# Decoder layer with a state-space mixer: the loads and weight splits ahead of the first group in another order

## The chip, the cores and the metric

One core of one Trainium2 chip. The metric is the device time of one execution in microseconds (us), as the median of several runs.

## The reference, cut to what matters

32 sequences of 128 tokens, model width 128. A state-space mixer, a cross attention and a top-4-of-16 expert layer, each followed by a layer norm:

```python
zxbcdt = einsum('bld,ed->ble', x, in_proj_w)        # z: 256, xBC: 512, dt: 4
xBC = silu(depthwise_conv(xBC, conv_w, 4 taps) + conv_b)
dt = softplus(dt + dt_bias);  A = -exp(A_log)
state = state * exp(A * dt) + (x_t * dt) B_t;  y_t = state C_t
y = (y + x_part * D) * silu(z);  y = y * rsqrt(mean(y * y) + eps) * norm_w
x = layernorm(x + y @ out_proj_w.T)
x = layernorm(x + softmax((x Wq + bq)(ctx Wk + bk).T) * norm_fact @ (ctx Wv + bv))
x = layernorm(x + sum over top 4 experts of w_e * (gelu(x w1_e + b1_e) w2_e + b2_e))
```

## The kernel before, in words

Each engine has its own list of instructions, written by hand, and engines wait for each other on counted semaphores. The work has four parts: a preparation, the groups, the expert steps, and a last sum with its norm. The change touches the preparation and the second pass of the groups.

**Groups.** The sequences go through in 8 groups of four. `group_loop` runs pass after pass; in each pass an engine works through its hand-written order (`LOADS` for SP, `PE_ORDER`, `ACT_ORDER`, `DVE_ORDER`, `POOL_ORDER`), in which each part has a lag: `("taps2", 0)` is work on this pass's group, `("res1", 1)` on the group before, `("split_x", -1)` on the next one. Parts whose group is out of range are left out, so the first pass holds only lags 0 and -1.

**Products in two halves.** The mixer's products are made of rounded high parts and remainders: `x_hi` and `x_lo` of a group's x, `conv_hi` and `conv_lo`, `z_hi` and `z_lo` of the weights, multiplied in three matmuls (`three`, L1465 to L1467). ScalarE makes the high part as a copy into the rounded type (`split_x` L723, L728, L731), VectorE subtracts (`x_low` L1023, L957, L960).

**Two ways to the convolution.** For the channel chunks 0 and 1 (`PLAIN`) the taps are multiplied into the weights: `conv_f` holds 4 taps x 512 columns, and `conv(c)` uses all taps. For the chunks 2 and 3 (`TAPPED`) `project(c)` uses only the last tap's place, into which the bare in_proj columns are copied (L951), and the taps are applied afterwards, by `first_tap` on ScalarE (L758) and `taps` on VectorE (L1049).

**Preparation by engine.** SP issues the loads one after another (L466 to L492): all sequences (`xT_all`, for the time step), conv_w, the first group's x, then the small weights, of which `dcol` takes four issues, and the bias b2. ScalarE's queue issues only in_w. TensorE waits for all of `xT_all` and in_w, makes the time step's projection for all 32 sequences (L1473), waits for the splits, and enters the groups with proj2. VectorE runs conv_f, the conv and z splits, the block of scaled small weights (L964 to L972), the time step chain (softplus and its products, L977 to L1011, into `dta`), the split of b2 into `b2_16` and `b2_lo` (L1016, L1018), `x_low` of the first group, then the groups: `group_dt` (L1031), which POOL's `adt` parts (L646) wait for, and the taps.

**Shared memory.** in_w, conv_wb, conv_f, z_half, xT_all, the time step's scratch, out_w, wv and bv lie in one arena that the groups' buffers take over. `arena_free` (L445) makes an engine wait until the projection, the splits, the time step chain and the nine scaled weights are done; ScalarE calls it ahead of its first first_tap, SP ahead of the first x_tok load in `load_x`, TensorE in its first turn_x. b2's stage and low part lie in the `rows` buffers, which `row_high` of the third pass writes first.

**First pass, in order.** TensorE: proj2, proj3, conv0, conv1, z0, seg0, seg1, z1, cb, seg2, turn_x, seg3, y0. ScalarE: first_tap2, first_tap3, split_x of group 1, silu0 (L746, L748), silu1, tap_tanh2, tap_tanh3, z_tanh, decay. z0 waits for silu0's tanh. SP: x_tok of group 0, the move of b2_lo, x and x_tok of group 1, ctx of group 0, x of group 2.

Of the kernel before, what the change touches and what calls it, by code (L numbers as in the profile page):

```python
# [25 lines left out]
F32 = mybir.dt.float32  # L26
# [10 lines left out]
P = 128  # L37
# [40 lines left out]
N_WEIGHTS = 20  # L78
# [6 lines left out]
def decoder_layer(nc, x, xT, ctxT, in_wT, conv_w, conv_wc, conv_b, norm_w, out_wT, dt_bias, a_log, d_param,  # L85
                  wq, bq, wk, bk, wv, bv, keysT, w1T, b1T, w2T, b2, rwT, rb, out):
    with ExitStack() as ctx:
# [97 lines left out]
        def take(*shape):  # L185
# [13 lines left out]
        conv_wb = take(TAPS, CONV)  # L199
        conv_f = take(TAPS, CONV)  # L200
# [139 lines left out]
            ("load_x", -1), ("load_ctx", 0), ("load_w1", 1), ("load_w2", 1))  # L340
# [104 lines left out]
        def arena_free(eng):  # L445

            eng.wait_ge(sem("dt_proj"), 1)
            eng.wait_ge(sem("masks_and_mixer"), 4)
            eng.wait_ge(sem("dt_done"), 14)
            eng.wait_ge(sem("masks_and_mixer"), 2)  # L450
            eng.wait_ge(sem("scaled"), N_SCALED)
# [10 lines left out]
        def _(sp):  # L462
            def load(dst, src, name="weights"):
                sp.dma_start(dst, src).then_inc(sem(name), 16)

            for q in range(4):  # L466
# [24 lines left out]
            load(b1_s[:, :, :], b1T)  # L491
            load(b2_stage, b2, "b2_loaded")  # L492
# [24 lines left out]

            load_x(0, 0)
            sp.wait_ge(sem("b2_split"), 2)
            load(b2_16[1:2, :, :].rearrange("p e d -> p (e d)"), b2_lo, "b2_moved")  # L520
            group_loop(sp, {"load_x": load_x, "load_w1": load_w(w1T, 0), "load_w2": load_w(w2T, 2), "load_ctx": load_ctx}, LOADS)
# [194 lines left out]
        def _(act):  # L716
            act.dma_start(in_w, in_wT).then_inc(sem("in_w_loaded"), 16)
# [16 lines left out]
            act.activation(a_exp[:, :], alog[:, :], ACT.Exp).then_inc(sem("dt_act"), 1)  # L734
# [105 lines left out]
            def row_high(c, p):  # L840

                wait(act, "x2", c + 1)
# [98 lines left out]
        def _(dve):  # L941
# [856 lines left out]
```

## Time and profile before

| | us |
|---|---|
| median of 3 runs | 589.92 (586.47 to 590.8) |
| the profiled execution | 586.79 |
| its span | 585.1 |
| PE, DVE, POOL, ACT busy | 489.0, 434.5, 384.8, 366.9 |

The profile is of one execution; its times are measured from the span's start. SPq and ACTq rows are the issues of DMAs. An idle time in square brackets is the engine's wait ahead of the row, and the arrow names what ended it.

### The profile page before, as it was taken

What the parts mean: (1) busy time and instruction counts of PE and PEld (TensorE: products, weight loads), DVE (VectorE), ACT (ScalarE), POOL (GpSimd) and SP (SyncE); (2) the same over time, 40 slices, a digit from 0 to 9 for tenths busy, and PEclk for the clock granted to TensorE, in tenths of its full rate; (3) what the DMA queues carried; (4) which work ended last, traced back from release to release, by engine and by line L of the source; (5) the groups of instructions that cost most, each with busy time, mean ns of one, the idle gap of its engine ahead of it and who ended that gap; (6) DMA issues with size and microseconds to landing.
All of it is one profiled execution on the core that took longest, in us unless ns stands there. A gap on an engine that the chain in (4) does not pass through costs nothing. (4 is left out here: it accounts for less than half of the span.)

```text
span 585.1 us, 15229 instructions
## 1 busy us (share of the span) xinstructions
PE 489.0 (84%) x4476; PEld 422.7 (72%) x4476; DVE 434.5 (74%) x1148; ACT 366.9 (63%) x857; POOL 384.8 (66%) x406
## 2 busy tenths in 40 slices
PE   2678998988899898989644889999998999996591
PEld 2657787877778687877533679899898998995230
DVE  1667789999898999998664797777677676765174
ACT  0434767677667767585534667787787787884044
POOL 6012423787888888787767777777777777777053
PEclk9999998999989998999755899999999999999597
DMA  8030203151332324141317566775566577573793
GB/s 283 19 84 1 66 29 109 33 166 38 106 91 87 113 90 119 38 128 43 122 47 145 138 111 106 165 167 138 113 159 154 97 153 171 81 193 132 291 334 93
DMA packets 97895, 69.55 MB, mean 119 GB/s; under 512 B 71770, under 2 KB 82658, under 8 KB 96673
## 3 DMA queue, kind: packets, MB, share of 16 engines
q1 hardware_dynamic: 83538, 47.02, 30.8%
q0 software_dynamic: 8768, 17.07, 10.9%
q10 hardware_dynamic: 5520, 4.59, 2.4%
q8 instruction: 38, 0.62, 0.5%
q14 instruction: 31, 0.25, 0.2%
HBM read 28.49 MB, written 23.35 MB: 89 GB/s over the span
## 5 line engine op out<-in xcount | busy, mean ns | idle before, releaser
L703 POOL DMA_INDIRECT parts_dram<-arena x144 | 155.4, 1079 | 46.0 <-issue 36.9
L685 POOL DMA_INDIRECT rows_dram<-rows,pos x128 | 134.1, 1047 | 44.8 <-issue 33.6
L904 ACT ACTIVATE arena<-bank,b_s 128x256 f32<-128x256 f32 (+1 forms) x320 | 124.3, 446 | 42.4 <-PE bank L1467 32.2
L1732 PE MATMUL bank<-w_all,arena 128*128 x512 | 97.8, 221 | 5.2 <-DVE arena L1381 3.7
L1733 PE MATMUL bank<-w_all,arena 128*128 x512 | 97.6, 221 | 0.0
L1734 PE MATMUL bank<-w_all,arena 128*128 x512 | 97.5, 221 | 0.0
L1398 DVE TENSOR_TENSOR arena<-bank,arena 128x256 f32<-128x256 f32 x72 | 30.6, 425 | 56.0 <-PE bank L1734 47.0
L1732 PEld LDWEIGHTS bank<-w_all,arena 128*128 128x128 f16 x512 | 50.4, 98 | 7.2 <-issue 6.2
L1733 PEld LDWEIGHTS bank<-w_all,arena 128*128 128x128 f16 x512 | 50.4, 98 | 1.6 <-issue 0.3
L646 POOL TENSOR_SCALAR_AFFINE_SELECT adt_hi<-dta_g 128x1024 fp32r<-128x1024 f32 x16 | 19.7, 1228 | 47.8 <-DVE dta_g L1031 32.8
L1734 PEld LDWEIGHTS bank<-w_all,arena 128*128 128x128 f16 x512 | 50.5, 99 | 0.0
L1381 DVE TENSOR_TENSOR arena<-arena 128x512 f16<-128x512 f32 x72 | 49.4, 686 | 0.3
L912 ACT ACTIVATE arena<-arena 128x512 f16<-128x512 f32 x72 | 45.4, 630 | 6.8
L1389 DVE TENSOR_TENSOR arena<-arena 128x512 f16<-128x512 f32 x72 | 49.1, 682 | 0.0
L654 POOL TENSOR_TENSOR var_e<-mv,eps 128x4 f32<-128x4 f32 x24 | 10.4, 434 | 53.2 <-DVE mv L1117 28.0
L1465 PE MATMUL bank<-x_lo,conv_hi 128*128 128x512 f32 x80 | 34.7, 434 | 9.4 <-DVE x_lo L1023 9.4
L1049 DVE SCALAR_TENSOR_TENSOR arena<-bank,tap_half,arena 128x508 f32<-128x508 f32 (+2 forms) x48 | 34.8, 740 | 5.5 <-ACT arena L758 4.3
L1465 PE MATMUL bank<-xT_g,w_all 128*128 128x256 f16 x128 | 36.6, 286 | 2.7 <-issue 1.4
L656 POOL TENSOR_TENSOR rstd<-var_e,minus_half 128x4 f32<-128x4 f32 x32 | 36.5, 1141 | 2.5
L1465 PE MATMUL bank<-w_stage,w_all 128*128 128x256 f16 x128 | 34.9, 273 | 2.5 <-ACT arena L904 2.5
L1466 PE MATMUL bank<-xT_g,w_all 128*128 128x256 f16 x128 | 36.6, 286 | 0.0
L1467 PE MATMUL bank<-xT_g,w_all 128*128 128x256 f16 x128 | 36.4, 284 | 0.0
(282 smaller groups left out, 1474.8 us busy)
## 6 DMA issues: line engine op xcount, KB each, us to landing
rows<-w_all SPq DMA_DIRECT2D x16, 512.0 KB
arena<-parts_dram SPq DMA_DIRECT2D x8, 1024.0 KB, 6.3
w_stage<-in_w1T_dram SPq DMA_DIRECT2D x16, 256.0 KB, 4.0
w_stage<-in_w2T_dram SPq DMA_DIRECT2D x16, 256.0 KB, 2.7
parts_dram<-arena POOLq DMA_INDIRECT x144
arena<-in_xT_dram SPq DMA_DIRECT2D x4, 512.0 KB, 6.9
xT_g<-in_xT_dram SPq DMA_DIRECT2D x8, 256.0 KB, 3.4
arena<-in_x_dram SPq DMA_DIRECT2D x8, 256.0 KB, 3.0
```

The lines of the kernel that those rows point to most:

```text
L656: pool.tensor_tensor(rstd[n][:, :], var_e[n][:, :], minus_half[:, :], ALU.pow).then_inc(sem(name_out), 1)
L685: pool.indirect_dma_start(rows_dram, bass.IndirectOffsetOnAxis(ap=pos[p][:, n:n + 1], axis=0), rows[p][:, t, k, :], None).then_inc(sem(f"r ...
L703: pool.indirect_dma_start(parts_dram, bass.IndirectOffsetOnAxis(ap=dst, axis=0), y_s[j % Y_RING][:, h, :], None, bounds_check=limit, oob_i ...
L904: ins = act.activation(hid[p][:, f, n * width:(n + 1) * width], banks[2 * p + f // 2][:, at:at + width], ACT.Gelu, bias=b1_s[:, bass.ds(e, ...
L912: act.activation(hid16[j % HID_RING][:, 0:2, 0, :], hid[p][:, 0:2, :], ACT.Copy).then_inc(sem("hid_high"), 1)
L1381: v.tensor_tensor(h[:, 0:2, 1, :], wide[:, 0:2, :], h[:, 0:2, 0, :], ALU.subtract).then_inc(sem("hid_low"), 1)
L1389: v.tensor_tensor(h[:, 2:4, 1, :], wide[:, 2:4, :], h[:, 2:4, 0, :], ALU.subtract).then_inc(sem("hid_low"), 1)
L1465: mm(ps, lhi, rlo, start=start, stop=False)
L1466: mm(ps, llo, rhi, start=False, stop=False)
L1732: mm(ps, hd[:, f, 1, rows_of_h], w2[:, f, 0, :], start=(f == 0), stop=False)
L1733: mm(ps, hd[:, f, 0, rows_of_h], w2[:, f, 1, :], start=False, stop=False)
L1734: ins = mm(ps, hd[:, f, 0, rows_of_h], w2[:, f, 0, :], start=False, stop=(f == NF - 1))
```

## The change

- conv_wb and conv_f hold chunks 0 and 1 only (`PLAIN_W` = 256 columns per tap). conv_wb is loaded first on SP, ahead of the sequences. The split of chunks 2 and 3 is made from in_w directly, for the last tap alone.
- The first group's x, dt_bias, A_log, out_w, wv and bv are issued from ScalarE's queue, behind in_w; dt_bias and A_log count on a semaphore of their own. The four `dcol` loads go to the end of SP's list, ahead of b2.
- ScalarE: the exponential of A_log first, then split_x of the first group, z, chunks 2 and 3, chunks 0 and 1.
- VectorE: `x_low` of the first group and the remainders ahead of the time step chain; the scaled weights behind the chain; the b2 split out of the preparation.
- The b2 split becomes a part `b2` of VectorE's second pass, behind `dt`; the move of its low part a part `b2_move` of SP's, ahead of `load_w1`. `row_high` of group 0 waits for the move.

```diff
-        conv_wb = take(TAPS, CONV)
-        conv_f = take(TAPS, CONV)
+        conv_wb = take(TAPS, PLAIN_W)
+        conv_f = take(TAPS, PLAIN_W)
...
-            ("load_x", -1), ("load_ctx", 0), ("load_w1", 1), ("load_w2", 1))
+            ("load_x", -1), ("load_ctx", 0), ("b2_move", 0), ("load_w1", 1), ("load_w2", 1))
...
-            ("gate1", 1), ("dt", 0), ("w1_low", 2), ("shift1", 2), ("taps2", 0), ("taps3", 0), ("w2_low", 2),
+            ("gate1", 1), ("dt", 0), ("b2", 0), ("w1_low", 2), ("shift1", 2), ("taps2", 0), ("taps3", 0), ("w2_low", 2),
...
+            load(conv_wb, conv_w.rearrange("(j c) -> j c", j=TAPS)[:, 0:PLAIN_W].partition_broadcast(P), "conv_w_loaded")
             for q in range(4):
...
-            load(conv_wb.rearrange("p j c -> p (j c)"), conv_w.partition_broadcast(P), "conv_w_loaded")
-            load(xT_g[0][:, :, :], xT3[:, 0:GT, :], "xT_loaded0")
-            load(dtb[:, :], dt_bias.partition_broadcast(P))
-            load(alog[:, :], a_log.partition_broadcast(P))
-            load(out_w, out_wT)
...
+            def move_b2(g, p):
+                if isinstance(g, int) and g == 1:
+                    sp.wait_ge(sem("b2_split"), 2)
+                    load(b2_16[1:2, :, :].rearrange("p e d -> p (e d)"), b2_lo, "b2_moved")
...
-            act.dma_start(in_w, in_wT).then_inc(sem("in_w_loaded"), 16)
+            load(in_w, in_wT, "in_w_loaded")
+            load(xT_g[0][:, :, :], xT.rearrange("d (s l) -> d s l", l=L)[:, 0:GT, :], "xT_loaded0")
+            load(dtb[:, :], dt_bias.partition_broadcast(P), "dt_w_loaded")
+            load(alog[:, :], a_log.partition_broadcast(P), "dt_w_loaded")
+            load(out_w, out_wT)
+            load(wv_s, wv)
+            load(bv_s, bv.partition_broadcast(P))
...
+            act.wait_ge(sem("dt_w_loaded"), 32)
+            act.activation(a_exp[:, :], alog[:, :], ACT.Exp).then_inc(sem("dt_act"), 1)
             act.wait_ge(sem("constants"), N_CONST)
-            act.wait_ge(sem("mixer_w"), 2 + len(TAPPED))
-            act.activation(conv_hi[:, :, :], conv_f, ACT.Copy).then_inc(sem("mixer_high"), 1)
             split_x(0, 0)
             act.wait_ge(sem("mixer_w"), 1)
             act.activation(z_hi[:, :], z_half, ACT.Copy).then_inc(sem("mixer_high"), 1)
+            act.activation(conv_hi[:, TAPS - 1, PLAIN_W:CONV], in_w[:, INNER + PLAIN_W:INNER + CONV], ACT.Copy
+                           ).then_inc(sem("mixer_high"), 1)
+            act.wait_ge(sem("mixer_w"), 2)
+            act.activation(conv_hi[:, :, 0:PLAIN_W], conv_f, ACT.Copy).then_inc(sem("mixer_high"), 1)
...
-            for c in TAPPED:
-                v.tensor_copy(conv_f[:, TAPS - 1, c * P:(c + 1) * P], in_w[:, INNER + c * P:INNER + (c + 1) * P]
-                              ).then_inc(sem("mixer_w"), 1)
...
+            x_low(0, 0)
             dve.wait_ge(sem("mixer_high"), 1)
...
+            v.tensor_tensor(conv_lo[:, TAPS - 1, tapped], in_w[:, INNER + PLAIN_W:INNER + CONV],
+                            conv_hi[:, TAPS - 1, tapped].bitcast(F32), ALU.subtract).then_inc(sem("masks_and_mixer"), 1)
+            dve.wait_ge(sem("mixer_high"), 3)
+            v.tensor_tensor(conv_lo[:, :, 0:PLAIN_W], conv_f, conv_hi[:, :, 0:PLAIN_W].bitcast(F32), ALU.subtract
                             ).then_inc(sem("masks_and_mixer"), 1)
...
-            dve.wait_ge(sem("b2_loaded"), 16)
-            b2_hi = b2_16[0:1, :, :].rearrange("p e d -> p (e d)")
-            v.tensor_scalar(b2_hi, b2_stage, W_SCALE, None, ALU.mult).then_inc(sem("b2_split"), 1)
...
-            x_low(0, 0)
+            dve.wait_ge(sem("weights"), 16 * N_WEIGHTS)
+            s = sem("scaled")
+            v.tensor_scalar(convb_half[:, :], convb[:, :], 0.5, None, ALU.mult).then_inc(s, 1)
...
+            def split_b2(g, p):
+                if not (isinstance(g, int) and g == 1):
+                    return
+                dve.wait_ge(sem("b2_loaded"), 16)
```

## Rows read from the trace of the kernel before

**Rows 1.** Time line, opening: start us, us, engine, line, out<-in, count [idle before].

```profile
10.34 13.81 PE L1473 MATMUL bank<-arena 128*128 128x4 f32 x64 [10.34 <-DMA arena<-in_xT_dram]
33.53 0.76 PE L1465 MATMUL bank<-x_lo,conv_hi 128*128 128x512 f32 x1 [9.38 <-DVE x_lo L1023]
...
12.95 0.29 DVE L946 TENSOR_SCALAR arena<-arena 128x256 f32<-128x256 f32 x1 [12.95 <-DMA arena<-in_conv_w_dram]
```

**Rows 2.** Time line of VectorE, 19 to 34 us.

```profile
21.37 0.42 DVE L960 TENSOR_TENSOR z_lo<-arena,z_hi 128x256 fp32r<-128x256 f32 x1
21.71 0.16 DVE L964 TENSOR_SCALAR convb_half<-convb 128x4 f32<-128x4 f32 x1
...
22.99 0.17 DVE L972 TENSOR_TENSOR keys_sq<-keys_s 128x16 f32<-128x16 f32 x1
24.19 0.29 DVE L977 TENSOR_TENSOR arena<-bank,dtb 128x128 f32<-128x128 f32 x1 [1.03 <-PE bank L1473]
...
29.05 0.29 DVE L1011 TENSOR_TENSOR dta<-arena,dta 128x128 fp32r<-128x128 f32 x1
29.26 1.21 DVE L1016 TENSOR_SCALAR b<-rows 1x2048 f16<-1x2048 f32 x1
30.50 2.28 DVE L1018 SCALAR_TENSOR_TENSOR rows<-rows,b 1x2048 f16<-1x2048 f32 x1
...
33.31 0.18 DVE L1031 COPY dta_g<-dta 128x48 f32<-128x48 f32 x1
```

**Rows 3.** Time line of ScalarE, 33 to 44 us.

```profile
35.27 0.78 ACT L758 ACTIVATE arena<-bank,convb_half,tap_half 128x512 f32<-128x512 f32 x1 [8.40 <-PE bank L1467]
...
40.36 0.69 ACT L746 ACTIVATE arena<-bank,convb_half 128x512 f32<-128x512 f32 x1 [2.51 <-PE bank L1467]
...
42.35 0.69 ACT L748 ACTIVATE arena<-bank,convb_half 128x512 f32<-128x512 f32 x1
43.11 0.69 ACT L746 ACTIVATE arena<-bank,convb_half 128x512 f32<-128x512 f32 x1
```

**Rows 4.** Time line of TensorE, 42 to 48 us.

```profile
42.67 0.40 PE L1467 MATMUL bank<-x_hi,conv_hi 128*128 128x512 f32 x1
43.09 0.39 PE L1465 MATMUL bank<-z_lo,x_hi 128*128 128x256 f32 x1
...
47.25 0.94 PE L1548 MATMUL bank<-arena 128*128 128x128 f32 x6 [1.53 <-DVE arena L1057]
```

**Rows 5.** Windows: stretch, length, busy PE, PEld, DVE, ACT, POOL, PEclk, DMA, GB/s.

```profile
0.00:10.30 10.30, 0.00 (x0) 0.00 (x0) 0.00 (x0) 0.00 (x0) 9.30 (x38) 1.00 0.82 300
...
6.00:7.00 1.00, 0.00 (x0) 0.00 (x0) 0.00 (x0) 0.00 (x0) 0.94 (x8) 1.00 1.03 422
...
33.50:38.40 4.90, 4.87 (x12) 3.83 (x13) 2.25 (x4) 2.08 (x3) 2.14 (x2) 1.00 0.66 181
```

**Rows 6.** SP's issues in time, then landings (median us) of issues from 33 and 35.

```profile
7.21 3.91 SPq L464 DMA_DIRECT2D dcol<-in_d_param_dram  x4
...
29.48 0.41 SPq L501 DMA_DIRECT2D arena<-in_x_dram  x1
...
33.45 0.58 SPq L464 DMA_DIRECT2D xT_g<-in_xT_dram  x1
...
xT_g<-in_xT_dram SPq DMA_DIRECT2D x1, 256.0 KB, 3.1
...
xT_g<-in_xT_dram SPq DMA_DIRECT2D x1, 256.0 KB, 5.9
```

**Rows 7.** Time line of VectorE, second pass.

```profile
59.22 4.50 DVE L1049 SCALAR_TENSOR_TENSOR arena<-bank,tap_half,arena 128x508 f32<-128x508 f32 x6 [1.74 <-ACT arena L758]
```

**Rows 8.** Windows in the third pass, columns as in rows 5.

```profile
94.00:95.80 1.80, 0.39 (x5) 0.32 (x4) 1.63 (x9) 1.08 (x3) 0.65 (x2) 1.00 0.45 129
...
97.00:98.00 1.00, 1.00 (x7) 1.00 (x6) 0.51 (x7) 0.45 (x2) 0.09 (x1) 0.50 0.87 268
...
100.00:101.00 1.00, 1.00 (x11) 0.84 (x10) 0.96 (x3) 0.61 (x2) 0.20 (x1) 1.00 0.00 0
```

More of the change, by code:

```diff
@@ L77 @@
 N_CONST = 26
-N_WEIGHTS = 20
+N_WEIGHTS = 18
+PLAIN_W = len(PLAIN) * P
 N_SCALED = 9
@@ L491, in _ @@
             load(b1_s[:, :, :], b1T)
+            for h in range(HEADS):
+                load(dcol[HD * (h % 2):HD * (h % 2) + HD, h // 2:h // 2 + 1],
+                     d_param[h:h + 1].partition_broadcast(HD))
             load(b2_stage, b2, "b2_loaded")
@@ L716, in _, with load @@
         def _(act):
-            act.dma_start(in_w, in_wT).then_inc(sem("in_w_loaded"), 16)
+            def load(dst, src, name="weights"):
+                act.dma_start(dst, src).then_inc(sem(name), 16)
+            load(in_w, in_wT, "in_w_loaded")
[5 more added lines that the diff above has]
+            load(bv_s, bv.partition_broadcast(P))
             def split_x(g, p):
@@ L840, in row_high @@
             def row_high(c, p):
+                if isinstance(c, int) and c == 0:
+                    act.wait_ge(sem("b2_moved"), 16)
                 wait(act, "x2", c + 1)
@@ L963, in _ @@
-            s = sem("scaled")
-            v.tensor_scalar(convb_half[:, :], convb[:, :], 0.5, None, ALU.mult).then_inc(s, 1)
-            v.tensor_scalar(tap_half[:, :, :], tap_w[:, :, :], 0.5, None, ALU.mult).then_inc(s, 1)
-            for c in range(2):
-                v.tensor_scalar(out_wn[:, c, :], out_w[:, c, :], normw[:, c:c + 1], None, ALU.mult).then_inc(s, 1)
-                v.tensor_scalar(d_diag[:, c, :], ident[:, :], dcol[:, c:c + 1], None, ALU.mult).then_inc(s, 1)
-            v.tensor_scalar(wv_n[:, :], wv_s, NORM_FACT, None, ALU.mult).then_inc(s, 1)
@@ L970, in _, with x_low @@
-            v.tensor_scalar(bv_n[:, :], bv_s, NORM_FACT, None, ALU.mult).then_inc(s, 1)
-            v.scalar_tensor_tensor(route_w[:, :], keys_s[:, :], 2.0, rw_s[:, :], ALU.mult, ALU.add).then_inc(s, 1)
-            v.tensor_tensor(keys_sq[:, :], keys_s[:, :], keys_s[:, :], ALU.mult).then_inc(sem("keys_sq"), 1)
+            def x_low(g, p):
+                wait(dve, "x_hi", g + 1)
+                wait(dve, "z_proj", 2 * (g - 1))
+                v.tensor_tensor(x_lo[p][:, :, OFF:OFF + L], xT_g[p][:, :, :],
+                                x_hi[p][:, :, OFF:OFF + L].bitcast(F32), ALU.subtract).then_inc(sem("x_lo"), 1)
@@ new lines, in _ @@
+            x_low(0, 0)
+            dve.wait_ge(sem("mixer_high"), 1)
+            v.tensor_tensor(z_lo[:, :], z_half, z_hi[:, :].bitcast(F32), ALU.subtract).then_inc(sem("masks_and_mixer"), 1)
+            dve.wait_ge(sem("mixer_high"), 2)
+            tapped = slice(PLAIN_W, CONV)
+            v.tensor_tensor(conv_lo[:, TAPS - 1, tapped], in_w[:, INNER + PLAIN_W:INNER + CONV],
+                            conv_hi[:, TAPS - 1, tapped].bitcast(F32), ALU.subtract).then_inc(sem("masks_and_mixer"), 1)
@@ L1012, in _ @@
                             ).then_inc(sem("dt_done"), 1)
-            dve.wait_ge(sem("b2_loaded"), 16)
-            b2_hi = b2_16[0:1, :, :].rearrange("p e d -> p (e d)")
-            v.tensor_scalar(b2_hi, b2_stage, W_SCALE, None, ALU.mult).then_inc(sem("b2_split"), 1)
-            dve.wait_ge(sem("b2_split"), 1)
-            v.scalar_tensor_tensor(b2_lo, b2_stage, W_SCALE, b2_hi, ALU.mult, ALU.subtract).then_inc(sem("b2_split"), 1)
-            def x_low(g, p):
-                wait(dve, "x_hi", g + 1)
-                wait(dve, "z_proj", 2 * (g - 1))
-                v.tensor_tensor(x_lo[p][:, :, OFF:OFF + L], xT_g[p][:, :, :],
-                                x_hi[p][:, :, OFF:OFF + L].bitcast(F32), ALU.subtract).then_inc(sem("x_lo"), 1)
@@ L1026, in _ @@
-            x_low(0, 0)
+            dve.wait_ge(sem("weights"), 16 * N_WEIGHTS)
+            s = sem("scaled")
+            v.tensor_scalar(convb_half[:, :], convb[:, :], 0.5, None, ALU.mult).then_inc(s, 1)
+            v.tensor_scalar(tap_half[:, :, :], tap_w[:, :, :], 0.5, None, ALU.mult).then_inc(s, 1)
+            for c in range(2):
+                v.tensor_scalar(out_wn[:, c, :], out_w[:, c, :], normw[:, c:c + 1], None, ALU.mult).then_inc(s, 1)
+                v.tensor_scalar(d_diag[:, c, :], ident[:, :], dcol[:, c:c + 1], None, ALU.mult).then_inc(s, 1)
@@ L1028, in group_dt @@
             def group_dt(g, p):
+                if isinstance(g, int) and g == 0:
+                    dve.wait_ge(sem("dt_done"), 14)
                 wait(dve, "adt", 4 * (g - 1))
@@ L1300, in early_plan @@
                 assert n_plan[0] == EARLY_PLANNED
-            group_loop(dve, {"early_plan": early_plan, "dt": group_dt, "x_low": x_low, "xdt": times_dt, "cb_masked": mask_cb, "res1": residual1,
+            group_loop(dve, {"early_plan": early_plan, "dt": group_dt, "b2": split_b2, "x_low": x_low, "xdt": times_dt, "cb_masked": mask_cb, "res1": residual1,
                              "shift0": shift_of(0), "shift1": shift_of(1), "v_out": v_out, "neg_max": row_max, "res2": residual2,
```

36 lines of the change are left out of this document (15 added, 21 removed).

## The prediction

> **What bounds the kernel now.** I read the page first: no engine is at its limit over the span, and the slices show an opening in which TensorE has hardly begun. Every edit but one lies there, so I took the time line of the first 60 us engine by engine, then the DMA landings, then windows around TensorE's pauses.
>
> TensorE does two things before the first group. From 10.34 it runs the time step projection, 64 records that end at 24.15 [rows 1]: it had waited for the last quarter of the sequences. Then it stands idle 9.38 us, and the first group begins at 33.53, released by VectorE's x_low [rows 1]. In that pause VectorE works off a list: the time step chain from 24.19 to 29.34, the bias split L1016 and L1018 from 29.26 to 32.71, x_low, and group_dt at 33.31 [rows 2]. The conv weights are not in the way: z_lo, the last split, ends at 21.79 [rows 2], before the projection does. So the list behind the projection bounds the opening, not the weights. From 33.53 the chain is first_tap on ScalarE, then silu0 at 40.36, which waited 2.51 us for TensorE's conv0 [rows 3]; z0 follows at 43.09, behind the tanh [rows 4].
>
> **The change part by part.** I work on the profiled execution: 586.79 us, a span of 585.1 and 1.7 around it.
>
> *Loads.* Half of conv_w goes (1.05 MB becomes 0.52 MB). By the shapes, in_w is 0.39 MB, the sequences 2.10, the first x 0.26, and out_w, wv and bv 0.26. Before, the last quarter of the sequences landed at 10.3 with 300 GB/s x 10.3 us = 3.09 MB moved [rows 5], of which 2.49 (in_w and the sequences) had to be. Now conv_w is ahead of the sequences on SP's queue and the first x, out_w, wv and bv go out on ScalarE's beside them: 2.10 + 0.52 + 0.39 + 0.26 + 0.26 = 3.53 MB by then. At the 422 GB/s of a full stretch [rows 5] that is later by 1.0 us (3.53 against 3.09, if the 0.6 MB of overtaking is gone) to 2.5 us (against 2.49, if it stays). I take 1.9: some overtaking by the small loads is left. The projection ends at 24.15 + 1.9 = 26.05.
>
> On the second queue the Trainium skill has a rule against this change: in "DMA: Bandwidth & Descriptors", section "Issuing engines are not separate DMA queues", transfers from different engines run on the same 16 DMA engines and interleave, and only issue time is saved. By it the 1.9 us stand; if ScalarE's queue brought bandwidth of its own, the sequences would land about as before and the sum would be 1.9 us lower. The trace of before has no stretch that tells the two apart.
>
> *Halved conv work, first x split early, z_lo and the tapped split moved.* Shorter passes of ScalarE and VectorE, all ahead of the projection's end. Even if the constants and the conv half landed only where conv_w does now, at 12.95 [rows 1], today's whole list of splits ends 8.84 us later (21.79), and that list loses half its elements. x_low needs 0.6 us and fits in. The projection's end at 26.05 leaves them more than 4 us; without that cover TensorE would start late by what is missing. The exponential of alog moves ahead too: off the chain, 0.
>
> *TensorE's start.* It goes straight from the projection into the group, 26.05 instead of 33.53: 7.5 us. What is late next? Three things behind it, none of them TensorE.
>
> *VectorE's list.* The chain needs 24.19 to 29.34, now 26.1 to 31.25. Then the block of scaled weights L964 to L972, moved behind it: 21.71 to 23.16, 1.45 us [rows 2], of which the ninth semaphore count comes after 1.37. Its loads are covered: dcol's four issues, 3.91 us from 7.21 [rows 6], move behind some eight short ones and so to about 15, half way to the block. So arena_free opens at 31.17 + 1.37 = 32.54, and group_dt is at 32.6 instead of 33.31. ScalarE's first_tap2 waits for arena_free: 32.6 instead of 35.27; both first taps are done by 34.1.
>
> *What is queued behind that.* On SP the arena's x_tok load waits for arena_free too: it goes from 29.48 to about 32.7 (0.14 us behind, as now) and the second group's xT_g, now at 33.45, comes one issue behind it at 33.2 [rows 6]. ScalarE's list has split_x of the second group ahead of silu0. The load landed 3.1 us after its issue with only 4 KB ahead of it; the next one, behind 410 KB of x_tok and ctx, took 5.9 [rows 6]. With the 256 KB of x_tok ahead I take 4.2, nearer the first, since most of x_tok's bytes are under way by then: 37.4, and both rows as bounds, 36.3 and 39.1. Split and then silu0, 0.6 later: 38.0 instead of 40.36. Now silu1 needn't wait for conv1 either (43.11, where the tanh had ended at 43.04 [rows 3]): 0.1. First-group gain 2.4 + 0.1 = 2.5 us, with bounds 0.8 and 3.6. So two thirds of TensorE's 7.5 us end in a wait for a transfer.
>
> *TensorE's new pause.* The group's first 30 matmuls took 33.53 to 43.07, 9.54 us [rows 1, 4]: done at 35.6. z0 needs the first tanh, 2.68 us behind silu0: 40.7. That is a pause of 5.1 us in place of 9.4. Twelve of the 30 took the first 4.9 us [rows 5] and the other 18 the 4.7 us after: 0.41 and 0.26 us each, near the 0.43 and 0.21 that 512 columns take at 1.2 and 2.4 GHz (the granted column reads 1.00 there all the same). In the third pass, after a stretch with TensorE busy 0.39 of 1.8 us, the granted clock fell to 0.50, the lower level, and was back some 3 us later [rows 8]; after the 1.53 us pause at 47.25 [rows 4] it did not fall. 5.1 us are much nearer the first. Behind the pause z0, two segments and z1 take 43.09 to 45.72 (47.25 less the wait of 1.53), 2.6 us with little slack behind: z1 releases ScalarE's z_tanh and decays, the segments release POOL's second adt. At half speed they cost up to 2.6 more, some of it in the 1.53 us that TensorE then waits anyway. Bounds 0 and 2.6, taken 1.4.
>
> *Bias split in the second pass.* 3.45 us (29.26 to 32.71) now sit on VectorE between group_dt and the second group's taps. There it has been idle 1.74 us, waiting for first_tap [rows 7]: 3.45 - 1.74 = 1.7 us late. What waits: taps, then res1 right behind the taps, its moments, and by them norm0 and the attention of the same group; I find no slack to give this back. The bounds are 0 (if TensorE or ScalarE prove to set that pass) and 3.45. The bias's DMA is one issue of 0.6 us on SP ahead of the w1 loads, which ScalarE takes up at the end of its list, and row_high waits for it a pass later: 0.
>
> **The sum.** -2.5 + 1.4 + 1.7 = +0.6 us on 586.79. That execution is 3.1 below the median of the runs shown, 589.92; the mean of all four executions is 588.5. I put the sum on that: 589.1. It is no change that could be measured: about 1% (5.9 us) is what a measurement of this kernel can tell from none.
>
> **Rivals.**
> 1. The clock holds over the pause. For: the 1.53 us pause did not cost it. Against: rows 8, and the pause is three times longer. -2.5 + 1.7 = -0.8: 587.7.
> 2. Slower: the second group's xT_g becomes the gate. Place: ScalarE, split_x ahead of silu0. Price: a landing 5.9 us after issue leaves 0.8 of the gain, and -0.8 + 1.4 + 1.7 = +2.3: 590.8. It decides from 5.0 us of landing on, where the gain (3.6 less 1.9) is no larger than the split's cost alone. For: x_tok's pieces go ahead on the same queue. Against: 3.1 us without them.
> 3. The bias split is hidden in the second pass. For: mixed on TensorE and the taps end together before res1. Against: that leaves no slack either. -2.5 + 1.4 = -1.1: 587.4.
> 4. The sequences land no later, so the whole start is 1.9 us earlier: 0.6 - 1.9 = -1.3: 587.2. Against: the bytes ahead.
> With 1, 3 and 4 together it would be -0.8 - 1.7 - 1.9 = -4.4: 584.1, still about 1%. That the change doesn't do what it says is out of the question for TensorE's start, but it may be so for the conv weights: they did not hold it up.
>
> **How the numbers follow.** Forecast 0.44, rivals 0.20, 0.13, 0.14 and 0.09. All lie between 587.2 and 590.8. The runs shown spread from 586.47 to 590.8, 2.2 to either side of their mean; with that, and the joint cases at either end, the range is 584.5 to 592.5. Over 1% faster needs nearly every favourable bound at once: 0.08. Over 1% slower needs a cost I have not found, such as a longer loss of clock in later passes: 0.06. Within: 0.86.
>
> **What would show it.** Right: the projection starting at 11.4 to 12.8; TensorE going on to the first group within 0.5 us; first_tap2 at 32 to 33; split_x of the second group directly ahead of silu0 with idle time released by a DMA; TensorE idle 4 to 6 us ahead of z0 and 1.2 GHz behind it; L1049 of the second group behind 3.4 us of bias split. Wrong: silu0 ahead of 36.5, the projection at 10.3, or a second pass that is no longer than before.

## The result: 0.44% slower, and the profile after

Median of 20 executions each: 590.75 us after (587.70 to 594.01), 587.56 before. The ratio is 1.0044, with an interval of 1.0024 to 1.0064: 0.0044 x 587.56 = 2.6 us slower. Timed again in another batch (e5 below) it was 1.0037, 1.0004 to 1.007. The profiled execution took 591.15 us with a span of 589.4, 4.3 more than before's 585.1.

The median lies 1.7 us above the forecast of 589.1 and inside its range. "No change that could be measured" did not hold: the whole interval lies above 1. That 589.1 comes so near is in part luck. It stands on 588.5 for the kernel before, whose median here is 0.9 lower. The +0.6 us of the sum itself came out as some 2.6 (3.2 between the two medians): the opening gained more than forecast, and one term, the bias split in the second pass, cost some three times its price.

**The opening** went nearly as forecast. The time line of the kernel after, TensorE, VectorE, ScalarE and SP (start us, us, engine, line, out<-in, count [idle before <-what released it]):

```profile
12.92 13.82 PE L1489 MATMUL bank<-arena 128*128 128x4 f32 x64 [12.92 <-DMA arena<-in_xT_dram]
26.59 0.78 PE L1481 MATMUL bank<-x_lo,conv_hi 128*128 128x512 f32 x1
...
35.96 0.40 PE L1483 MATMUL bank<-x_hi,conv_hi 128*128 128x512 f32 x1
40.19 0.58 PE L1481 MATMUL bank<-z_lo,x_hi 128*128 128x256 f32 x1 [3.83 <-ACT arena L757]
...
26.84 0.29 DVE L985 TENSOR_TENSOR arena<-bank,dtb 128x128 f32<-128x128 f32 x1 [11.77 <-PE bank L1489]
...
33.48 1.45 ACT L767 ACTIVATE arena<-bank,convb_half,tap_half 128x512 f32<-128x512 f32 x2 [4.05 <-DVE route_w L1030]
36.94 0.63 ACT L729 ACTIVATE x_hi<-xT_g 128x512 fp32r<-128x512 f32 x1 [2.02 <-DMA xT_g<-in_xT_dram]
37.48 0.67 ACT L755 ACTIVATE arena<-bank,convb_half 128x512 f32<-128x512 f32 x1
...
33.83 0.50 SPq L464 DMA_DIRECT2D xT_g<-in_xT_dram  x1
```

Read it in the order of the list. The projection starts 2.6 us later than in [rows 1], because the sequences land later, and TensorE goes straight from it into the group, 6.9 us earlier than its 33.53. VectorE now stands idle for 11.77 us ahead of the time step chain; keep that number. The chain and the scaled weights follow, and first_tap2, which waits for the last of these, is at 33.48 (35.27 in [rows 3]). Then ScalarE waits 2.02 us for xT_g, and silu0 is at 37.48 where it was at 40.36: 2.9 us won. TensorE has run out of work and stands for 3.83 us ahead of z0, which is at 43.09 in [rows 4].

The window of the kernel after behind that pause (columns as in [rows 5]):

```profile
40.20:44.60 4.40, 4.40 (x16) 4.01 (x17) 3.24 (x5) 2.73 (x5) 0.90 (x1) 0.50 0.00 0
```

The granted clock is 0.50, the lower level, for the 16 matmuls behind the pause. Some of the gain goes there: the second group's dta_g, the point where VectorE takes up the second pass, is 2.21 us earlier than before (55.08 against 57.29).

**The second pass** loses all of it. In the rows, adt_hi and adt_lo are POOL's two `adt` instructions, shift is a part of the group's layer norm on VectorE and x1_T its transposed result on TensorE; x1_T leads to the q product (L1616, in the kernel after L1632) and the scores, whose maximum is neg_max. VectorE, POOL and TensorE of the kernel before:

```profile
57.29 0.19 DVE L1031 COPY dta_g<-dta 128x48 f32<-128x48 f32 x1
...
67.93 0.16 DVE L1126 SCALAR_TENSOR_TENSOR shift<-mv,rstd 128x4 f32<-128x4 f32 x1 [1.26 <-POOL rstd L656]
68.01 0.68 DVE L1143 TENSOR_TENSOR v_s<-bank,bv_n 77x512 f32<-77x512 f32 x1
...
74.40 0.48 DVE L1150 TENSOR_REDUCE neg_max<-bank 128x4 f32<-128x308 f32 x1 [1.37 <-PE bank L1621]
...
57.68 1.09 POOL L646 TENSOR_SCALAR_AFFINE_SELECT adt_hi<-dta_g 128x1024 fp32r<-128x1024 f32 x1 [9.53 <-DVE dta_g L1031]
58.72 1.09 POOL L646 TENSOR_SCALAR_AFFINE_SELECT adt_lo<-dta_g 128x1024 fp32r<-128x1024 f32 x1
...
69.87 0.66 PE L1609 MATMUL bank<-ident,arena 128*128 128x128 f32 x4 [0.35 <-ACT arena L853]
...
71.37 1.10 PE L1616 MATMUL bank<-x1T_s,wq_s 128*128 128x512 f32 x2
```

The same three engines of the kernel after:

```profile
55.08 0.19 DVE L1047 COPY dta_g<-dta 128x48 f32<-128x48 f32 x1
55.19 1.20 DVE L1038 TENSOR_SCALAR b<-rows 1x2048 f16<-1x2048 f32 x1
56.42 3.06 DVE L1040 SCALAR_TENSOR_TENSOR rows<-rows,b 1x2048 f16<-1x2048 f32 x1
59.41 4.49 DVE L1065 SCALAR_TENSOR_TENSOR arena<-bank,tap_half,arena 128x508 f32<-128x508 f32 x6
...
68.07 0.96 DVE L1142 SCALAR_TENSOR_TENSOR shift<-mv,rstd 128x4 f32<-128x4 f32 x1 [1.26 <-POOL rstd L653]
68.96 0.68 DVE L1159 TENSOR_TENSOR v_s<-bank,bv_n 77x512 f32<-77x512 f32 x1
...
77.45 0.48 DVE L1166 TENSOR_REDUCE neg_max<-bank 128x4 f32<-128x308 f32 x1 [2.84 <-PE bank L1637]
...
55.46 1.88 POOL L643 TENSOR_SCALAR_AFFINE_SELECT adt_hi<-dta_g 128x1024 fp32r<-128x1024 f32 x1 [9.63 <-DVE dta_g L1047]
57.30 3.13 POOL L643 TENSOR_SCALAR_AFFINE_SELECT adt_lo<-dta_g 128x1024 fp32r<-128x1024 f32 x1
...
67.92 1.10 POOL L643 TENSOR_SCALAR_AFFINE_SELECT adt_hi<-dta_g 128x1024 fp32r<-128x1024 f32 x1
68.98 2.81 POOL L643 TENSOR_SCALAR_AFFINE_SELECT adt_lo<-dta_g 128x1024 fp32r<-128x1024 f32 x1
...
70.77 1.12 PE L1625 MATMUL bank<-ident,arena 128*128 128x128 f32 x4 [3.50 <-ACT arena L864]
...
72.97 1.91 PE L1632 MATMUL bank<-x1T_s,wq_s 128*128 128x512 f32 x2
```

Windows from x1_T to the scores, of before and then of after:

```profile
69.90:74.40 4.50, 4.36 (x29) 3.63 (x30) 2.31 (x3) 3.97 (x8) 2.44 (x2) 1.00 0.00 1
...
70.80:77.40 6.60, 6.60 (x29) 5.57 (x30) 2.47 (x4) 4.19 (x8) 0.99 (x1) 0.57 0.00 0
```

From dta_g to neg_max, which ends the scores of the pass, before took 74.40 - 57.29 = 17.11 us and after takes 77.45 - 55.08 = 22.37: 5.26 us more. Taken apart at the rows:

- dta_g to the first taps: 1.93 before, 4.33 after: +2.40. The split's second instruction took 2.28 us in the opening of before [rows 2] and takes 3.06 here. POOL's two adt instructions, which in before ran 1.09 us each right behind dta_g, take 1.88 and 3.13 beside it.
- the shift: 0.16 us before, 0.96 after, beside POOL's next adt_hi, which starts 0.15 us ahead of it. The instruction behind the shift starts 0.08 us behind the shift's start before, 0.89 after: +0.81.
- x1_T on TensorE to neg_max: 4.53 before, 6.68 after: +2.15. TensorE has waited 3.50 us for the late norm (0.35 before), and behind the pause the granted clock is 0.50, the lower level, until about 76 us (0.57 in the mean of the window, 1.00 in before): the q product takes 1.91 us instead of 1.10.

2.40 + 0.81 + 2.15 = 5.36, less 0.05 at each of two places between. So neg_max of the second pass is 3.05 us later than before, though the pass began 2.21 earlier. In the last pass it is 2.38 later (299.82 against 297.44), close to the 2.6 us of the timing.

### The profile page after: what moved, and what is told of

The parts are those of the page before. It is cut to its first block and busy times, and to the rows that moved or that the text cites. A ratio compares the mean times of both kernels' runs of the same rounds, so it can differ in the third digit from the quotient of the medians.

```text
span 589.4 us, 15226 instructions
## 1 busy us (share of the span) xinstructions
PE 492.1 (83%) x4476; PEld 425.1 (72%) x4476; DVE 434.0 (74%) x1147; ACT 366.4 (62%) x858; POOL 389.8 (66%) x406
## 2 busy tenths in 40 slices
DMA packets 98279, 69.03 MB, mean 117 GB/s; under 512 B 71770, under 2 KB 83170, under 8 KB 97185
## 3 DMA queue, kind: packets, MB, share of 16 engines
q0 software_dynamic: 8768, 17.07, 10.7%
## 5 line engine op out<-in xcount | busy, mean ns | idle before, releaser
L1582 PE MATMUL bank<-arena 128*128 128x64 f32 x256 | 35.7, 262 | 0.0
```

## The experiments

My theory: the opening's gain is real and reaches the second dta_g; all of the loss comes from where the b2 split was put, in three parts (the split and POOL's adt holding each other up, POOL's next adt meeting the shift, and the clock that TensorE loses in the pause that follows). The first rival: the loss belongs to the opening, by its clock fall or by the later sequences, and is only seen in the second pass. The second: the second pass costs just the split's 1.7 us, and the rest is the spread of executions.

**e1_b2_in_pause and e9_b2_in_pause: the split in VectorE's pause.** The kernel after, with the split taken out of the second pass and put into the 11.77 us in which VectorE waits for the projection. e9 is the same kernel in another batch.

```diff
+            dve.wait_ge(sem("b2_loaded"), 16)
+            v.tensor_scalar(b2_hi, b2_stage, W_SCALE, None, ALU.mult)...
+            v.scalar_tensor_tensor(b2_lo, b2_stage, W_SCALE, b2_hi, ALU.mult, ALU.subtract)...
             dve.wait_ge(sem("dt_w_loaded"), 32)
             dve.wait_ge(sem("dt_proj"), 1)
...
-            ("gate1", 1), ("dt", 0), ("b2", 0), ("w1_low", 2),
+            ("gate1", 1), ("dt", 0), ("w1_low", 2),
```

> The changed kernel with one part moved: the bias split stands ahead of VectorE's time step chain, where VectorE waited 11.8 us for the projection. Theory A (the bias split in the second pass made the kernel slower, the opening itself is a gain): the pass ends 2.2 us sooner than before at the second dta_g, as in the changed kernel, and keeps that to neg_max of the first group (near 72.2 instead of 77.45), no pause of 3.5 us ahead of x1_T; time about 5 us under the changed kernel and 2.2 under before, ratio to before near 0.996. Theory B (the reordered opening upsets the second pass, by its clock or by POOL, wherever the split stands): neg_max stays near 75 to 77 and the ratio is 1.000 to 1.004.

> The changed kernel with the bias split alone moved ahead of the time step chain, timed a second time because the first interval (0.9955 to 1.0027) could not tell the theories apart. Theory A (the split's place in the second pass is the whole loss): ratio to before 0.995 to 0.999, the two timings together below that of the changed kernel (1.0044 and 1.0037). If the opening were the loss: 1.002 or more.

VectorE and TensorE of e1's second pass:

```profile
55.39 0.19 DVE L1043 COPY dta_g<-dta 128x48 f32<-128x48 f32 x1
57.32 4.50 DVE L1061 SCALAR_TENSOR_TENSOR arena<-bank,tap_half,arena 128x508 f32<-128x508 f32 x6 [1.74 <-ACT arena L767]
...
66.03 0.16 DVE L1138 SCALAR_TENSOR_TENSOR shift<-mv,rstd 128x4 f32<-128x4 f32 x1 [1.26 <-POOL rstd L653]
...
72.51 0.48 DVE L1162 TENSOR_REDUCE neg_max<-bank 128x4 f32<-128x308 f32 x1 [1.37 <-PE bank L1633]
...
67.98 0.65 PE L1621 MATMUL bank<-ident,arena 128*128 128x128 f32 x4 [0.36 <-ACT arena L864]
```

The pass is before's again: 1.74 us idle ahead of the taps (as in [rows 7]), 0.16 for the shift, a pause of 0.36, and 72.51 - 55.39 = 17.12 us to neg_max. The first rival falls: with the same opening, clock fall included (TensorE paused 3.92 us ahead of z0), neg_max is 1.9 us earlier than before. The time: 0.9991 (0.9955 to 1.0027) and 1.0005 (0.9972 to 1.0038). Each interval overlaps that of the kernel after; the mean of the two, 0.9998, is 0.4% below the mean of its two timings, 1.0044 and 1.0037. So the loss is gone, but the 1.9 us of the opening are no gain that these runs can show: both ratios came out above what I had expected (0.996, and 0.995 to 0.999).

**e2_b2_alone: that part of the change alone.** The kernel before, with only the split and its move in the second pass.

```diff
-            dve.wait_ge(sem("b2_loaded"), 16)
-            v.tensor_scalar(b2_hi, b2_stage, ...)
+            def split_b2(g, p):
+                if not (isinstance(g, int) and g == 1):
+                    return
...
-            ("gate1", 1), ("dt", 0), ("w1_low", 2),
+            ("gate1", 1), ("dt", 0), ("b2", 0), ("w1_low", 2),
```

> The kernel before with the bias split and its move alone put into the second pass. The opening loses the split's 3.45 us: x_low near 29.3, TensorE's first group near 30.1, second dta_g near 53.9 instead of 57.29. Theory A: the second pass then costs 5.3 us more, as in the changed kernel, so that neg_max comes near 76.3 instead of 74.40, and the kernel is about 2 us slower than before, ratio 1.002 to 1.004. Rival (the split costs the pass only the 1.7 us that I forecast, the rest came from the opening): neg_max near 72.7, about 1.7 us faster, ratio 0.997.

VectorE of e2:

```profile
54.79 3.06 DVE L1026 SCALAR_TENSOR_TENSOR rows<-rows,b 1x2048 f16<-1x2048 f32 x1
...
66.43 0.96 DVE L1136 SCALAR_TENSOR_TENSOR shift<-mv,rstd 128x4 f32<-128x4 f32 x1 [1.26 <-POOL rstd L659]
```

Taken out of the preparation, the split lets the second dta_g come 3.85 us earlier (53.44), and the second pass gives it all back: neg_max at 74.66, 0.26 later than before. 74.66 - 53.44 = 21.22, 4.1 more than 17.11, with the same 3.06 and 0.96 as in the kernel after and a pause of 3.49. I had expected 76.3 for neg_max, by the 5.3 of the kernel after: the first two parts are the same here (dta_g to the taps 4.33, shift to the next instruction 0.89), but from x1_T (69.13) to neg_max it takes 5.53, so the clock's part is 1.00 and not 2.15. The loss needs nothing else of the change. The time, 1.0022 (0.9984 to 1.006), is not told from before.

**e3_warm_second: the clock's part.** The kernel after, with 14 matmuls, whose product nobody reads, in the pause ahead of x1_T of the first group.

```diff
             def x1_T(b, p):
+                if isinstance(b, int) and b == 0:
+                    for _ in range(14):
+                        mm(mids[0][:, :], after[:, :], conv_hi[:, TAPS - 1, :], start=True, stop=True)
                 wait(pe, "x1", b + 1)
```

> The changed kernel with 14 matmuls more on TensorE ahead of the first group's x1_T, 128 x 512 into a bank that is free there; nobody reads their product. They fill the pause of 3.5 us. If the lower clock behind that pause is what doubles the matmuls from x1_T to the scores, these run at the upper clock and neg_max comes about 2.2 us sooner, near 75.2; time 1 to 2 us under the changed kernel. If the loss is the late shift and norm alone, neg_max stays at 77 and the time doesn't move.

TensorE and VectorE of e3:

```profile
67.34 3.43 PE L1624 MATMUL bank<-conv_hi,after 128*128 128x512 f32 x14
70.97 0.66 PE L1628 MATMUL bank<-ident,arena 128*128 128x128 f32 x4 [0.20 <-ACT arena L864]
...
72.46 1.10 PE L1635 MATMUL bank<-x1T_s,wq_s 128*128 128x512 f32 x2
...
75.49 0.48 DVE L1166 TENSOR_REDUCE neg_max<-bank 128x4 f32<-128x308 f32 x1 [1.38 <-PE bank L1640]
```

The shift still takes 0.96 us (from 68.26) and x1_T comes no earlier, but the q product is back at 1.10, and x1_T to neg_max takes 75.49 - 70.97 = 4.52 instead of 6.68 (4.53 in before), at a granted clock of 1.00 from 70.90 to 75.40. So the third part of the sum above is the clock's alone. The time is 0.9994 (0.9955 to 1.0032), lower than that of the kernel after, though the intervals overlap.

**e4_pool_after_b2: POOL's part.** The kernel after, with POOL's adt of the second group waiting for the split.

```diff
                 wait(pool, "dta_g", g + 1)
+                if isinstance(g, int) and g == 1 and h == 0:
+                    pool.wait_ge(sem("b2_split"), 2)
```

> The changed kernel with one wait more: POOL begins the second group's adt only when the bias split is done. If VectorE and POOL hold each other up there, the split shrinks from 4.2 us to the 3.45 us of the opening and the taps start at 58.7 instead of 59.41; adt then takes 2 x 1.09 us instead of 1.88 and 3.13. POOL's norm behind it comes no later than 62, ahead of res1. Time 0 to 0.8 us under the changed kernel. If they do not, the split stays at 4.2 us.

VectorE and POOL of e4:

```profile
56.49 2.28 DVE L1042 SCALAR_TENSOR_TENSOR rows<-rows,b 1x2048 f16<-1x2048 f32 x1
58.70 4.49 DVE L1067 SCALAR_TENSOR_TENSOR arena<-bank,tap_half,arena 128x508 f32<-128x508 f32 x6
...
58.93 1.09 POOL L645 TENSOR_SCALAR_AFFINE_SELECT adt_hi<-dta_g 128x1024 fp32r<-128x1024 f32 x1 [12.73 <-DVE rows L1042]
```

Kept apart, the split takes 1.20 and 2.28, adt_hi 1.09, and the taps are 58.70 - 55.15 = 3.55 behind dta_g (at 55.15): 1.62 later than before's 1.93, which is the forecast's 1.7 with nothing on top. The shift, too, is 0.16 again: here POOL's next adt comes 0.14 us behind it (67.51 against 67.37). What did not come back is the clock: x1_T paused 1.92 us and the clock fell all the same, some 1.5 us after the work had resumed. Windows of e4, the pause and what follows:

```profile
67.20:69.20 2.00, 0.14 (x1) 0.00 (x0) 1.83 (x4) 1.63 (x5) 1.75 (x2) 1.00 0.83 252
69.30:70.70 1.40, 1.33 (x10) 1.13 (x10) 0.96 (x2) 1.40 (x4) 1.40 (x2) 1.00 0.00 1
70.80:74.20 3.40, 3.40 (x12) 2.45 (x12) 1.31 (x3) 2.43 (x5) 0.98 (x1) 0.54 0.00 0
```

neg_max at 75.30 is 20.15 behind dta_g: 3.04 more than before, 1.62 by the taps and 1.50 by the clock (x1_T to neg_max 6.03), less 0.08. The time, 1.0023 (0.9986 to 1.0061), is told neither from before nor from after.

**e5_after_again: the kernel after, once more**, as a yardstick for the second batch.

> The changed kernel itself once more, on the chip and among the runs of before that the next kernels are timed with. From its first timing: ratio 1.002 to 1.006. In its trace the split in the second pass again takes 4.2 us beside POOL's adt, the pause ahead of x1_T is again 3.5 us, and neg_max of the first group comes 3 us later than before.

1.0037 (1.0004 to 1.007), the second dta_g at 55.15. The slowdown is no accident of one batch. The trace has the 3.06 and the 0.96 again, and a pause of 3.47, but dta_g to neg_max takes 76.77 - 55.15 = 21.62, 4.51 more than before and not 5.26. The first two parts repeat (dta_g to the taps 4.33, shift to the next instruction 0.89 us); the clock's part does not: x1_T (70.84) to neg_max takes 5.93, 1.40 more than before. So 2.15 is the largest of the four clock parts at this place (the others are 1.40 here, 1.00 in e2 and 1.16 in e11 below), and the price of the place is 4.1 to 5.3 us.

**e7_warm_first: the opening's clock.** e1, with 12 matmuls whose product nobody reads ahead of the first z0.

```diff
+                    if isinstance(g, int) and g == 0 and h == 0:
+                        for _ in range(12):
+                            mm(mids[0][:, :], after[:, :], conv_hi[:, TAPS - 1, :], start=True, stop=True)
                     wait(pe, "conv_tanh", len(PLAIN) * g + h + 1)
```

> The kernel with the bias split ahead of the chain, and 12 matmuls more on TensorE ahead of the first group's z0, 128 x 512 into a bank that is free there; nobody reads their product. They fill 2.8 of the 3.9 us of the first pause. If that pause brings the clock down, z0, the segments and z1 run at the upper clock and end near 42.9 instead of 44.6; z_tanh1 no longer waits 1.6 us for them, and the second dta_g comes 0.7 to 1.5 us sooner than 55.39. If the clock was down for another reason, the matmuls still take 0.21 us per 256 columns and nothing moves.

A miss as an experiment: the 12 ended at 38.95, since the clock was at full speed, and 1.85 us of the pause stayed. Windows of e7, that rest and what follows:

```profile
38.90:40.80 1.90, 0.05 (x1) 0.00 (x0) 0.51 (x2) 1.89 (x3) 0.00 (x0) 1.00 0.19 69
40.80:44.40 3.60, 3.60 (x13) 3.21 (x14) 2.98 (x5) 2.74 (x5) 0.25 (x1) 0.53 0.00 0
```

The clock fell as before, and the second dta_g was at 55.63, no earlier than in e1 (the projection had started 0.58 us later than in e1). The time was 0.994 (0.9904 to 0.9975), for which its trace offers no reason: its neg_max of the last pass, 299.29, is later than before's. But the profiled execution, 590.21 us, was the slowest of its ten. What made the others faster stays open; I draw nothing from it.

**e8_scaled_early, e6_x1_early and e10_x1_early: a shorter list behind the projection.** e8 is e1 with the block of scaled weights ahead of the time step chain as well. e6 adds that the second group's xT_g is loaded at the end of the preparation, into its own buffer, instead of behind `arena_free` and x_tok. e10 is e6 in another batch.

```diff
+            dve.wait_ge(sem("weights"), 16 * N_WEIGHTS)
+            v.tensor_scalar(convb_half[:, :], convb[:, :], 0.5, None, ALU.mult).then_inc(s, 1)
...
             dve.wait_ge(sem("dt_w_loaded"), 32)
             dve.wait_ge(sem("dt_proj"), 1)
...
+            load(xT_g[1][:, :, :], xT3[:, GT:2 * GT, :], "xT_loaded1")
...
-                if not isinstance(g, int) or g > 0:
+                if not isinstance(g, int) or g > 1:
                     wait(sp, "x_lo", g - 1)
```

> The changed kernel with the bias split and the scaled weights ahead of the time step chain, but the second group's xT_g load left behind the arena. If the transfer is what silu0 waits for, all but the transfer moves: first_tap2 near 32.0, x_tok's issue near 31.9 and xT_g's near 32.4, landing 3.0 to 3.2 us later, silu0 near 36.0 instead of 37.48: 1.5 us, the whole of what the block took. If first_tap or conv0 bounds silu0, it moves by more than 2 us.

> The changed kernel with three parts moved: the bias split and the block of scaled weights ahead of VectorE's time step chain, into its 11.8 us of waiting, and the second group's xT_g loaded at the end of the preparation, behind b2, without waiting for the arena. If the opening is bound as I read it (scaled weights, then the transfer ahead of silu0), first_tap2 starts near 32.0 instead of 33.48, split_x finds its data and silu0 starts near 34 instead of 37.48, TensorE's pause ahead of z0 shrinks from 3.8 us to under 1 and its clock stays up; second dta_g near 51.5 instead of 55.08, neg_max near 69 instead of 77.45. Time 5 us under before, ratio 0.990 to 0.994, and 8 under the changed kernel. Rival (later passes give it back, by falls of the clock at other places): the trace's gain at neg_max is there, but the ratio stays above 0.996.

> The kernel with the split, the scaled weights and the second group's load early, timed a second time. First ratio 0.9942; if it holds, 0.992 to 0.997.

ScalarE and TensorE of e6:

```profile
33.92 0.63 ACT L730 ACTIVATE x_hi<-xT_g 128x512 fp32r<-128x512 f32 x1
34.45 0.68 ACT L756 ACTIVATE arena<-bank,convb_half 128x512 f32<-128x512 f32 x1
...
37.17 0.39 PE L1479 MATMUL bank<-z_lo,x_hi 128*128 128x256 f32 x1 [0.73 <-ACT arena L758]
...
42.42 2.08 PE L1562 MATMUL bank<-arena 128*128 128x128 f32 x8 [2.63 <-DVE arena L1071]
```

In e8 first_tap2 is at 32.36, but ScalarE waits 2.18 us for xT_g and silu0 is at 36.53, 0.95 earlier than after (I had expected 1.5): the transfer holds it. In e6 the transfer's wait is gone: silu0 at 34.45, 3.0 earlier than after, and TensorE's pause ahead of z0 is 0.73 with no fall of the clock. A new wait stands in its place, 2.63 us ahead of cb, for VectorE. neg_max of the second pass is at 71.07 in e6 and 69.85 in e10, where before has 74.40; I had expected 69. The times: e8 0.996 (0.9925 to 0.9995), e6 0.9942 (0.9908 to 0.9977), e10 0.9923 (0.9892 to 0.9954), a median of 583.02 us against 588.07. This version beats both kernels. The second timing is needed for that: in the batch of the first, e7, with no gain over e1 in its trace, came out as low as e6. In the second, e10's interval lies below that of e9, which has only the split moved. e8 and e6 are not told apart by their times.

**e11_b2_second: the price of the place once more.** e10 with nothing changed but the split, which is back in the second pass.

```diff
-            dve.wait_ge(sem("b2_loaded"), 16)
-            v.tensor_scalar(b2_hi, b2_stage, W_SCALE, None, ALU.mult)...
+            def split_b2(g, p):
+                if not (isinstance(g, int) and g == 1):
+                    return
...
-            ("gate1", 1), ("dt", 0), ("w1_low", 2),
+            ("gate1", 1), ("dt", 0), ("b2", 0), ("w1_low", 2),
```

> The same as the kernel with all three parts early, but for the bias split, which stands in VectorE's second pass as in the change. Nothing else differs, so the distance of the two is the price of that place. Theory A: the split takes 4.2 us beside POOL's adt, TensorE pauses 3.5 us ahead of x1_T, the way from second dta_g to the first neg_max is 21 to 22.4 us instead of 17.1, and the ratio is 0.005 to 0.009 above the other, near 1.000. If the price is the 1.7 us that I forecast: 18.8 us and 0.003 above.

1.0029 (0.9998 to 1.006), a median of 590.72: the 0.8% that e10 had won is gone, and the two intervals do not touch. From dta_g to neg_max it takes 75.47 - 54.09 = 21.38, e10 69.85 - 52.74 = 17.11: 4.3 us in the second pass, with the same 3.06, 0.96 and 3.50 us pause as after. The timed distance, 1.0029 - 0.9923 = 0.0106 or 6.2 us, is more than these 4.3 and than the 0.005 to 0.009 that I had expected. In the profiled executions 1.35 us of the difference stands ahead of the split: that much later is e11's second dta_g, where cb, behind the same pause of 2.63 us as in e10, took 1.94 us instead of 1.16.

The second pass and the last, from VectorE's time line, and the timed ratio. A time line is one execution: those of e1 (584.76 us) and e9 (584.63) were among the fastest of their twelve, e11's (593.4) among the slowest, so the last column but one does not rank the kernels; the ratio does.

| | second dta_g | dta_g to neg_max | neg_max, last pass | ratio |
|---|---|---|---|---|
| before | 57.29 | 17.11 | 297.44 | |
| after | 55.08 | 22.37 | 299.82 | 1.0044 |
| e5, after again | 55.15 | 21.62 | 299.84 | 1.0037 |
| e1, split in the pause | 55.39 | 17.12 | 296.38 | 0.9991 |
| e9, the same | 55.68 | 17.07 | 297.58 | 1.0005 |
| e2, split alone moved | 53.44 | 21.22 | 300.66 | 1.0022 |
| e3, clock kept up | 55.27 | 20.22 | 297.27 | 0.9994 |
| e4, POOL kept apart | 55.15 | 20.15 | 299.46 | 1.0023 |
| e7, e1 with warm matmuls | 55.63 | 17.11 | 299.29 | 0.994 |
| e8, scaled weights early too | 54.24 | 17.12 | 298.41 | 0.996 |
| e6, x early too | 53.96 | 17.11 | 293.78 | 0.9942 |
| e10, the same | 52.74 | 17.11 | 294.59 | 0.9923 |
| e11, as e10, split in the second pass | 54.09 | 21.38 | 302.18 | 1.0029 |

## Why the prediction was wrong, step by step

- **Loads and projection: right, a little small.** The projection was put at 12.2 (11.4 to 12.8) and started at 12.92. The sequences came 2.6 us later, just above the upper bound of 2.5, so rival 4, that they land no later, falls. By the projection's start 277 GB/s x 12.9 us = 3.57 MB had moved, the 3.53 of the forecast, and with both queues at work no microsecond of that stretch moved more than 405 GB/s, where before had up to 459. The rule of the Trainium skill that I weighed there ("DMA: Bandwidth & Descriptors", section "Issuing engines are not separate DMA queues") has one set of engines behind both queues, and the trace agrees. How much of the 2.6 us is due to the loads on ScalarE's queue, and how much to conv_w, which now goes ahead on SP's own, no run parts.
- **TensorE straight into the group, and the lists behind it: right.** first_tap2 was put at 32.6 and came at 33.48, because the projection ended 0.7 us later (26.74) and the chain with it. xT_g, issued at 33.83, was there at 36.94, so 3.1 us after its issue, not the 4.2 I took between the two rows: of the bounds 3.1 and 5.9 the lower one held. Rival 2 names the right wait (ScalarE did stand 2.02 us for that transfer, and e6 shows that it held back silu0) but not its price: that its 590.8 is the measured median is luck, since the landing of 5.9 us that it needs did not happen. silu0 came at 37.48 instead of 38.0.
- **First-group gain less clock: right in kind, and better than forecast.** Forecast -2.5 + 1.4 = -1.1; measured -2.21 at the second dta_g: silu0 came 2.88 earlier, and 0.67 was lost behind it. The pause was 3.83 us (5.1 forecast), and the clock did fall, so rival 1 falls.
- **The step that failed: "Bias split in the second pass", 3.45 - 1.74 = 1.7 us, with 3.45 as its upper bound.** It measured 5.3 us in the kernel after, 4.5 in its second execution (e5), 4.1 where it was the only change (e2), 4.3 against e10 (e11). The subtraction itself was right: e4, where POOL waits, measured 1.62 at the taps. Three things stood outside it, and the bound assumed that nothing could. First, the split's price came from a stretch in which POOL did nothing of the kind; in the second pass POOL's adt starts some 0.4 us behind dta_g, so into the split. Second, the shift met POOL's next adt (0.81). Third, I looked for slack behind the taps and, finding none, took the delay as passed on one to one; but it opens a pause on TensorE, which had work of its own up to then, and the clock falls (1.00 to 2.15; e3 takes it away). I had priced a clock fall for the opening's pause from [rows 8] and did not ask the same question of the pause that my own 1.7 us would open.
- **Rival 3, the split hidden: falls.** The taps had 1.74 us of idle time ahead of them and the split took more.
- **The sum.** -2.21 + 5.26 = +3.05 at neg_max of the second pass, +2.38 in the last pass, 2.6 us of the median. The chance of 0.06 for slower by over 1% named "a longer loss of clock in later passes"; a loss of clock it was in part, a pass earlier and smaller.
- **What stays open.** How much of a gain survives the rest of the program. One execution's offset against before wanders by 1 to 3 us from stage to stage: the kernel after itself moved from +3.05 in the second pass to +1.58 in the fifth and +2.65 in the sixth. The 1.7 to 1.9 us that e1 and e9 have at the second pass's neg_max are lost for the most part at one place in both executions: the offset is -2.78 and -2.12 in the fifth pass, -0.88 and +0.01 in the sixth. Between the two TensorE waits 2.35 us ahead of the product with wk_s (192.06 in e1, 192.73 in e9), where before waits 1.44, and the granted clock is 0.79 and 0.62 in the mean from 190 to 198 us, where before has 1.00. So the early start seems to open a pause with the same price as the one in the second pass; no run has tested it.

## What to carry to other kernels

Fixed work belongs in a wait that an engine already has (here 11.77 us of VectorE in the preparation), not at the head of a pass in which that engine sets the chain: the same 3.45 us cost nothing that could be seen in one place and 4.1 to 5.3 us in the other. Price an insertion with three rows, not one: the instruction's duration, what the engine beside it does in those microseconds, and how long TensorE will stand when the delay reaches it. A wait on a transfer that appears when everything ahead of it gets faster, as xT_g behind x_tok, can be worth as much as the work that was shortened: loading it earlier brought silu0 forward by 2.1 us more (36.53 to 34.45), in the fastest version of this study.

## What the runs showed that I had not expected

**VectorE and POOL took turns, instruction by instruction.** With the durations that each has alone, the rows of the kernel after follow from waiting in turn. adt_hi starts at 55.46, while L1038 runs until 56.39; 56.39 + 1.09 would be 57.48, and it ends at 57.34. L1040 starts at 56.42; 57.34 + 2.28 would be 59.62, and it ends at 59.48. adt_lo starts at 57.30; 59.48 + 1.09 would be 60.57, and it ends at 60.43: each time one whole instruction behind the other engine's end, less 0.14. The shift, begun at 68.07, ends at 69.03, with POOL's adt_hi (69.02). The taps, which read one of their tensors from PSUM, take 4.49 us in e4 with both adt instructions beside them and 4.51 in the first group of before with POOL idle. The Trainium skill has this: "SBUF — State Buffer", section "Who interferes with whom", says that VectorE and GpSimd share one pair of ports as an exclusive lock, that an instruction of VectorE with two SBUF inputs, or one in a mode that uses both pairs of ports, meets a GpSimd instruction that reads SBUF, and that the one issued second stands still until the first is done. The trace agrees with it in each of these rows; whether L1038, with one input in SBUF, ran in such a mode no row shows. Turns are not the whole of it. adt_lo, begun at 68.98, takes 2.81 us: it stood until three instructions of VectorE in a row were done, the v_s of 68.96 and two behind it, which ended at 70.84 (70.84 + 1.09 less 0.14 is its end, 71.79). Between L1038 and L1040, where POOL got in, VectorE had a gap of 0.03 us; here it had none.

**A faster start moved a collision.** POOL's next adt waits for TensorE's last product with the adt before, whose buffer it writes. In before that product ended at 69.52 and the adt came at 69.68, 1.75 us behind the shift. In after VectorE was late and TensorE was not: its product ended at 67.27, so POOL went on at 67.92, straight behind its own rstd, and the shift, 0.15 us behind that, had to wait. In e1 and e10 the whole pass moves together, and the shift takes 0.16 us.

**The length of a pause alone did not decide the clock.** In before, 1.53 us ahead of cb left it up [rows 4]; behind 1.85 us in e7 and 1.92 in e4 it fell. And e6 and e10, one and the same kernel, both paused for 2.63 us ahead of cb: in e6 the clock was 0.50 behind it and cb took 2.08 us, in e10 it stayed up and cb took 1.16. Windows of e6 behind the pause:

```profile
42.40:45.00 2.60, 2.58 (x10) 2.48 (x11) 1.62 (x3) 0.00 (x0) 0.00 (x0) 0.50 0.00 0
```

The same stretch of e10:

```profile
42.40:45.00 2.60, 2.60 (x21) 2.50 (x22) 2.51 (x6) 0.00 (x0) 0.00 (x0) 1.00 0.00 0
```

Twenty-one matmuls in one, ten in the other. The second dta_g is 1.2 us later in e6 (53.96 against 52.74), of which 0.13 was there ahead of cb. Such a difference between two executions of one kernel can be a part of the spread of all the times here; which part is not shown.
